# Attention: a head's values and key steps copied by GpSimd instead of VectorE

### What is the reference?

```python
q = _fq_sym(q, axis=-1)          # integer levels and a step per row
k = _fq_sym(k, axis=-1)
v = _fq_sym(v, axis=2)
attn = jnp.einsum('bhqd,bhkd->bhqk', q, k)
attn = jax.nn.softmax(attn.astype(jnp.float32), axis=-1)
attn = _fq_unsigned(attn, axis=-1)      # round(x / (max/255)) * (max/255)
out = jnp.einsum('bhqk,bhkd->bhqd', attn, v)
```

### What does the change do?

GpSimd's loop gets the copies: the second half of this head's values and steps after the next head's key parts are scaled and before this head's second query columns, and the first half of the next head's after those and before the next head's first query columns. Each waits for the same counts as before. The semaphore `x_keys_seen` is only added to, between two waits; nothing waits for it.

```diff
--- before.py
+++ after.py
@@ -1714,6 +1714,7 @@
         peak_ready = sem("x_peak_ready")
         q_cols_ready = sem("x_q_cols_ready")
         keys_ready = sem("x_keys_ready")
+        keys_seen = sem("x_keys_seen")
         scored = sem("x_scored")
         exp_ready = sem("x_exp_ready")
         rounded = sem("x_rounded")
@@ -1879,14 +1880,33 @@
                 pool.tensor_copy(q_cols[:, :, PARTS + 5:PARTS + 6], q_cols[:, :, PARTS:PARTS + 1])
                 pool.drain().then_inc(q_cols_ready, 1)
 
+            def take_keys(h, of, half, this_head):
+
+                tiles = slice(half * (TILES // 2), (half + 1) * (TILES // 2))
+                if half:
+                    pool.wait_ge(exp_ready, h * STEPS + 2)
+                    pool.sem_inc(keys_seen, 1)
+                    pool.wait_ge(weighed, h * (STEPS // PAIRED) + RING // PAIRED)
+                    pool.sem_inc(keys_seen, 1)
+                elif this_head:
+                    pool.wait_ge(exp_ready, h * STEPS + STEPS * 3 // 4 + 2)
+                    pool.sem_inc(keys_seen, 1)
+                    pool.wait_ge(weighed, h * (STEPS // PAIRED) + (STEPS * 3 // 4 + RING) // PAIRED)
+                    pool.sem_inc(keys_seen, 1)
+                pool.tensor_copy(v_h[:, tiles, :], v_int[:, tiles, bass.ds(of * Q_DIM, Q_DIM)])
+                pool.tensor_copy(k_step_h[:, tiles].rearrange("p (t a) -> p t a", a=1), k_step[:, tiles, bass.ds(of, 1)])
+                pool.drain().then_inc(keys_ready, 1)
+
             def body(h, next_head, this_head):
                 if next_head and this_head:
                     for pair in range(KEY_PAIRS):
                         pool.wait_ge(k_peak_in[pair], (h + 1) * 16)
                     scale_keys(pool, h + 1, k_int, k_step, k_float, k_pair, k_parts).then_inc(k_parts_ready, 1)
                 if this_head:
+                    take_keys(h, h, 1, True)
                     query_columns(h, 1)
                 if next_head:
+                    take_keys(h, h + 1, 0, this_head)
                     query_columns(h + 1, 0)
             each_head(pool, body)
 
@@ -2057,21 +2077,6 @@
 
             def body(h, next_head, this_head):
                 before = h * (PASSES * PASS_PEAKS)
-
-                def take_keys(of, half):
-
-                    if not this_head:
-                        dve.wait_ge(consts, 1)
-                    tiles = slice(half * (TILES // 2), (half + 1) * (TILES // 2))
-                    if half:
-                        dve.wait_ge(exp_ready, h * STEPS + 2)
-                        dve.wait_ge(weighed, h * (STEPS // PAIRED) + RING // PAIRED)
-                    elif this_head:
-                        dve.wait_ge(exp_ready, h * STEPS + STEPS * 3 // 4 + 2)
-                        dve.wait_ge(weighed, h * (STEPS // PAIRED) + (STEPS * 3 // 4 + RING) // PAIRED)
-                    dve.tensor_copy(v_h[:, tiles, :], v_int[:, tiles, bass.ds(of * Q_DIM, Q_DIM)])
-                    dve.tensor_copy(k_step_h[:, tiles].rearrange("p (t a) -> p t a", a=1), k_step[:, tiles, bass.ds(of, 1)])
-                    dve.drain().then_inc(keys_ready, 1)
 
                 def largest(n):
 
@@ -2115,10 +2120,6 @@
                     largest(n - 1)
                     if this_head and n >= ROUND_LAG:
                         round_step(n - ROUND_LAG)
-                    if n == STEPS // 8 and this_head:
-                        take_keys(h, 1)
-                    if n == STEPS * 7 // 8 and next_head:
-                        take_keys(h + 1, 0)
 
                     for s in range(PASSES):
                         if this_head and n == s * STEPS_PER_PASS + INVERT_AT:
```

### What does the profiler show before the change?

One profiled execution on the slowest core, in us unless ns is written; L12 is line 12 of the kernel. 1 busy time (PEld: TensorE's weight loads), 2 busy tenths in 40 slices (PEclk: granted clock), 3 DMA queues, 4 the chain that ended last, 5 costly groups with the idle time before them and its releaser, 6 DMA issues. The chain is left out here.

```text
span 6140.0 us, 97715 instructions
## 1 busy us (share of the span) xinstructions
PE 5468.7 (89%) x26676; PEld 2018.8 (33%) x26676; DVE 4122.7 (67%) x11220; ACT 3780.6 (62%) x5231; POOL 1124.4 (18%) x1129
## 2 busy tenths in 40 slices
PE   8995977969579999999999999999999999686999
PEld 5552333424222222222222222222322222233444
DVE  6774343144668888888878888888888888453443
ACT  2221032101019899899989899999999999622332
POOL 6772000001621111120210112012021110011000
PEclk9997999989799999999999999999999999898999
DMA  3333101242231101101101110110111110232000
GB/s 97 101 100 104 43 17 42 78 136 64 71 81 25 21 23 25 23 22 26 28 16 25 27 25 19 27 24 20 27 27 21 23 25 15 88 127 71 33 29 21
DMA packets 334131, 279.01 MB, mean 45 GB/s; under 512 B 225913, under 2 KB 242585, under 8 KB 333487
## 3 DMA queue, kind: packets, MB, share of 16 engines
q1 hardware_dynamic: 327854, 255.04, 16.7%
q0 software_dynamic: 5760, 17.89, 0.8%
HBM read 168.36 MB, written 62.56 MB: 38 GB/s over the span
## 5 line engine op out<-in xcount | busy, mean ns | idle before, releaser
L2027 ACT ACTIVATE x_expd<-x_ps_s,x_k_step_h 128x1024 f32<-128x1024 f32 x2048 | 2280.8, 1116 | 22.8 <-PE x_ps_s L1965 11.9
L2100 DVE TENSOR_SCALAR x_levels<-x_expd 128x1024 bf16<-128x1024 f32 x2048 | 1519.6, 743 | 40.8 <-ACT x_expd L2027 32.0
L2088 DVE CUSTOM_DVE_ANT_0 x_larger<-x_ps_side,x_gaps 128x512 bf16<-128x512 f32 x2008 | 1386.0, 690 | 45.8 <-PE x_ps_side L1946 27.3
L2039 ACT ACTIVATE x_gaps<-x_ps_side 128x512 f32<-128x512 f32 x2008 | 1194.6, 595 | 182.7 <-PE x_ps_side L1934 160.5
L1965 PE MATMUL x_ps_s<-x_q_aug,x_k_aug 102*128 102x512 bf16 x4096 | 1091.6, 386 | 54.3 <-ACT x_expd L2027 53.2
L1983 PE MATMUL x_ps_d<-x_expd,x_ones 128*32 128x512 f32 x8208 | 1098.2, 613 | 0.0
L1946 PE MATMUL x_ps_side<-x_k_peak,x_q_peak 96*128 96x512 bf16 x2008 | 799.5, 398 | 84.1 <-DVE x_part_peak L2088 78.0
L1934 PE MATMUL x_ps_side<-x_k_peak,x_q_peak 96*128 96x512 bf16 x2008 | 782.0, 389 | 78.9 <-issue 56.1
L1946 PEld LDWEIGHTS x_ps_side<-x_k_peak,x_q_peak 96*128 96x128 bf16 x2008 | 193.9, 97 | 1308.8 <-DVE x_part_peak L2088 1218.9
L1965 PEld LDWEIGHTS x_ps_s<-x_q_aug,x_k_aug 102*128 102x128 bf16 x4096 | 394.2, 99 | 604.7 <-ACT x_expd L2027 277.2
L1865 POOL TENSOR_TENSOR x_minus_peak<-x_peak,q_step 128x16 f32<-128x16 f32 x32 | 7.3, 228 | 2833.8 <-DVEq L2094 2833.8
(11 more groups left out here) (364 smaller groups left out, 5380.3 us busy)
## 6 DMA issues: line engine op xcount, KB each, us to landing
a_x<-in_x SPq DMA_DIRECT2D x64, 256.0 KB, 3.6
x_q_peak<-qT SPq DMA_DIRECT2D x32, 384.0 KB
x_k_aug<-kT SPq DMA_DIRECT2D x32, 384.0 KB
f_rows<-slots SPq DMA_DIRECT2D x9, 1030.0 KB
x_exp_sum<-inverses SPq DMA_DIRECT2D x33, 256.0 KB
a_c<-in_ctx SPq DMA_DIRECT2D x32, 256.0 KB, 3.9
a_graw<-kernel_padded SPq DMA_DIRECT2D x32, 256.0 KB, 3.9
base<-a_x SPq DMA_DIRECT2D x32, 256.0 KB, 2.9
```

What stands on the lines that cost most here:

```text
L2027: act.activation(expd[n % RING][:], ps_s[n % 2][:], ACT.Exp, bias=LN_P_LEVELS, scale=k_step_h[:, kt:kt + 1]).then_inc(exp_ready, 1)
L2039: act.activation(gaps[g % 2][:], bank, ACT.Abs).then_inc(gap_used, 1)
L2088: dve.tensor_tensor_reduce(larger[g % 2][:], bank, gaps[g % 2][:], 0.5, LOWEST, ALU.add, ALU.max, part_peak[:, tile, pair:pair + 1]).then_ ...
L2100: dve.tensor_scalar(levels[n % LEVEL_RING][:], expd[n % RING][:], ROUNDER, ROUNDER, ALU.add, ALU.subtract).then_inc(rounded, 1)
```

### How long did it take before?

| | |
|---|---|
| median of 3 runs | 6139.91 us (6134.96 to 6140.05) |
| the profiled execution | 6142.01 us, span 6140.0 us |
| granted TensorE clock, mean | 0.943 |
| PE / ACT / DVE / POOL busy | 5468.7 / 3780.6 / 4122.7 / 1124.4 us |
| attention, first to last exponential | 1889.2 to 5305.1 us |
| exponentials (ACT, L2027) | 2048 times 1116 ns, 22.8 us idle before them |
| absolute values (ACT, L2039) | 2008 times 595 ns, 182.7 us idle before them |
| rounding (DVE, L2100) | 2048 times 743 ns |
| the copies (DVE, L2072 and L2073) | 32 times each, median 458 and 373 ns |

### Did it help?

Faster: a run takes 1.4% less time than it did.

The kernel after takes 6051.72 us in the median of 4 runs (6045.77 to 6061.87), the one before 6139.31 us: 0.986 of it, 95% interval 0.9843 to 0.9878, or 88 us less.

The account below looks back on a forecast made before the run. The prediction took ScalarE to bound the attention stage, one exponential and one Abs every 1.53 us. From 6140 us it took 63 (next head's copies) and 4 (other half's) and added 6 (VectorE slowed): 6079 us, range 6045 to 6112.

Parts of the forecast that it names:

- ScalarE sets the pace, and VectorE's extra time reaches it through TensorE: Attention stage: ScalarE's Abs waits for a TensorE product that waits for VectorE's read; an undisturbed step starts every 1.53 us.
- The loss per head: Next head's copies after the row maxima: 3.6 and 4.8 us lost in two stretches, mean 4.2; 15 copies make 63 us.
- the sum: Whole kernel: 6140 - 63 - 4 + 6 = 6079 us.
- The reduced clock belongs to the copies: TensorE's clock at the next head's copies: 0.87 against 1.00 in the control without copies, blamed on the copies.
- a second wait of 1.49 us: ScalarE's later Abs after the next head's copies; if the clock falls anyway, 15 times 1.49, 22 us, stay: 6101 us.
- The other half's copies: This head's half, copied by VectorE: one wait of 0.27 us each, 16 times, 4 us to be gained.
- GpSimd's copies: Added on GpSimd, about 1.1 us each pair, mostly idle time: slows VectorE by 0.2 us for each of 32, 6 us.

### Why was the prediction right, and where its sizes were off?

The forecast was 6079 us (6045 to 6112); 6051.72 us were measured. The direction and the mechanism held, and the gain was 88 us in place of 61.

**Main cause: a collision.** Before, VectorE copied the next head's values in step 112 of 128, just as GpSimd started that head's query columns. There the cast took 1.29 us and the small copy 0.57, where they take 0.42 and 0.17 with GpSimd idle. With the two copies left on VectorE but made eight steps earlier the kernel took 6071.16 us (the kernel before, run beside it: 6132.19); with GpSimd made to wait for them in the same place, 6080.34 us. Most of the gain therefore needs no change of engine; it needs the copies and GpSimd's work kept apart.

The Trainium skill (SBUF — State Buffer, section "Who interferes with whom") says that VectorE's instructions in its fast two-port modes and GpSimd share a port pair, that "Whoever issues first gets the shared pair for the whole instruction", and that the other blocks. The trace agrees: GpSimd's product, begun 0.10 us after a rounding of VectorE, took 1.52 us in place of 1.07; VectorE's cast, begun 0.51 us into that product, ended 0.28 us after it did; and the small copy ended with GpSimd's next cast.

**ScalarE sets the pace, and VectorE's extra time reaches it through TensorE: right.** ScalarE waited 2.24 us for an absolute value after the copies; without them no wait of over 0.12 us is left there, and the idle time before all absolute values fell from 182.7 to 99.0 us. One detail was different from what was said: the product for the absolute value does not wait for VectorE itself. It stands in TensorE's stream behind the other product, and that one waits.

**The loss per head, put at 4.2 us: too small, and partly saved by luck.** Steps 112 to 123 shrank from 24.0 to 19.2 us, 4.85 a head and 73 us for 15 heads against the 63 of the sum. The estimate was the mean of the losses in two stretches of the trace, 3.6 and 4.8 us. They ended after 13 and 15 us, while the heads still lost some tenths in steps 120 to 123; over all twelve steps these two heads took 4.8 and 6.5 us longer than after. Both also had the reduced clock, which 5 of the 15 heads did not, so as a sample they were too costly. The two errors worked against each other.

**The reduced clock belongs to the copies: right.** The forecast left open that it would fall anyway, with a second wait of 1.49 us in each head, 22 us in all, lost. Before, steps 112 to 115 ran at a mean granted clock of 0.70 to 0.83 of full in 10 of 15 heads, so part of them at the lower level of 1.2 GHz. TensorE had stood 2.2 us in all 15. The second wait, 1.49 to 1.62 us, came in those 10 heads and in none of the others. After, these steps ran at 1.00, the upper level of 2.4 GHz, in all 15. From step 112 to 123 heads with the full clock took 22.2 us (the last of them 21.2), the others 24.0 or 25.7, the mean 24.0. So about 3.0 of the 4.85 us are waits alone (45 us in all) and 1.8 are the clock (27 us). With VectorE held by further copies of its own and GpSimd waiting, so that TensorE stood 1.78 us, the reduction came back in 3 heads. The Trainium skill (TensorE: Matmul & The Clock Gate, "What's actually happening") says that the gate follows how busy TensorE has been recently; the trace agrees so far as the clock fell in these steps only beside such a standstill, between 0.4 us before its end and 2.0 us after it.

**The other half's copies, in step 16, at 0.27 us: right.** The trace gives 0.34 a head, 5 us.

**GpSimd's copies, put at 0.2 us each, 6 us: wrong.** With GpSimd making each pair of copies twice the kernel took 6050.73 us, and the steps in which they run were no longer than with each made once (steps 96 to 103 took 12.20 us, the undisturbed time). They start in steps 2 and 99, where GpSimd is otherwise idle, and what they take from VectorE stays within its slack. The small copy took 0.21 us, where 0.4 had been assumed.

**Not in the sum at all:** before, VectorE had a pause of 0.33 us in step 60 that cost 0.35 us in every head, 5 us. After, a pause of the same length lies in step 76 and costs nothing: steps 72 to 91 take 30.62 us in both kernels. The profile shows no release for it. Why it lies where it does was not isolated. The last four steps of a head together with the first eight of the next also became 0.2 us shorter, 3 us, and the cause of that stays open too.

The terms now add up: 73 + 5 + 5 + 3 = 86 us, and the attention is 85 shorter.

### What carries over to other kernels?

Before work is moved to another engine, compare the duration of the same instruction where its neighbour engine is idle and where it is busy: 0.42 against 1.29 us told here that the place was wrong, and a move of eight steps gave about 61 of the 88 us. In a loop that one engine bounds, look for the steps that are longer than the rest and price them by the spacing of that engine's instructions over a dozen steps, up to where it is even again, since a stop is paid on in later ones and may cost TensorE's clock. Price more than one or two turns of the loop: here 10 of 15 heads had the reduced clock and 5 had not. A pause elsewhere (step 60) can move with any change of an engine's code, so 5 to 10 us of a comparison, a tenth of a per cent or two, may not be the edit's.

### What did the runs show of the hardware?

- A GpSimd product of 128x512 took 1.52 us in step 112 of the kernel before and of the kernel after, in all 15 heads, where it started 0.10 us after a VectorE rounding of 0.69 us had begun. It took 1.07 us where it started while VectorE made a maximum (`x_larger`). So GpSimd lost 0.45 us to the rounding, and VectorE's copies then lost 1.27 us together to GpSimd.
- A standstill of TensorE of 0.95 us brought no reduced clock in any of 15 heads, one of 1.78 us in 3, one of 2.2 us in 10. In a head with the lower level (the kernel with further copies on VectorE), TensorE's four-matmul group of scores took 1.91 us in place of 1.03:

```profile
2712.73 0.58 PE L1949 MATMUL x_ps_side<-x_k_peak,x_q_peak 96*128 96x512 bf16 x1 [1.79 <-DVE x_part_peak L2095]
...
2713.53 1.91 PE L1968 MATMUL x_ps_s<-x_q_aug,x_k_aug 102*128 102x512 bf16 x4
```

- VectorE had short pauses with no releaser whose places changed with the loop's code: step 60 before, step 76 after, steps 92 and 108 with one half moved. Those in steps 60, 92 and 108 cost 0.35 us each, the one in step 76 nothing. The first two of them:

```profile
2853.79 0.69 DVE L2088 CUSTOM_DVE_ANT_0 x_larger<-x_ps_side,x_gaps 128x512 bf16<-128x512 f32 x1 [0.33 <-issue]
```

```profile
2844.55 0.69 DVE L2093 CUSTOM_DVE_ANT_0 x_larger<-x_ps_side,x_gaps 128x512 bf16<-128x512 f32 x1 [0.33 <-issue]
```

- For these shapes GpSimd is not far behind VectorE: 0.61 against 0.42 us for the cast of 128x512 from int8 to bf16, and 0.21 against 0.17 us for 128x16.
